# Two weight widths in a gated recurrence: reset gate and z's bias at 32 columns

**Profiler page.** How to read it: one execution, slowest core, us unless ns; L and a number is a source line. 1 busy time by engine, 2 the same in 40 slices (tenths; PEclk the granted TensorE clock), 3 DMA queues, 4 the chain that set the end, 5 groups by cost and what they waited for, 6 DMA issues and landing times.

```text
span 1197.8 us, 32486 instructions
## 1 busy us (share of the span) xinstructions
PE 946.5 (79%) x14196; PEld 571.5 (48%) x14196; DVE 635.8 (53%) x1093; ACT 500.1 (42%) x809; POOL 170.8 (14%) x129
## 2 busy tenths in 40 slices
PE   0188988965799966896799997766898989579777
PEld 0034444443677733554477984333444444334444
DVE  7232535444444437884653223567578685643763
ACT  0154525411544464883643541425222333344743
POOL 6600000000000001121071217200011010100210
PEclk9999999996899987998899998786999999979899
DMA  9150000000000000000523751100000000000001
GB/s 372 33 225 3 3 3 3 4 3 2 2 2 3 3 1 2 4 4 2 207 83 106 214 155 50 36 0 1 1 1 2 2 2 2 2 1 0 3 2 36
DMA packets 24700, 47.27 MB, mean 39 GB/s; under 512 B 2288, under 2 KB 19056, under 8 KB 22896
## 3 DMA queue, kind: packets, MB, share of 16 engines
q1 hardware_dynamic: 19776, 31.00, 6.9%
q0 software_dynamic: 4784, 14.20, 3.9%
HBM read 37.59 MB, written 7.60 MB: 38 GB/s over the span
## 4 chain that ended last, share of the span: by engine, by line
PE 57%; DVE 18%; ACT 12%; issue 6%; POOL 3%; DMA 1%; ACTq 0%; DVEq 0%; SPq 0%; POOLq 0%
PE psum L555 8%; PE psum L873 6%; PE psum L2345 5%; PE psum L1206 5%; PE psum L490 3%; PE psum L1617 3%; PE psum L1626 3%; PE psum L2368 2%; PE psum L807 2%; PE psum L765 2%; PE psum L962 2%; PE psum L1590 2%; POOL arena L1946 2%; PE psum L712 2%; ACT arena L1273 2%
## 5 line engine op out<-in xcount | busy, mean ns | idle before, releaser
L749 POOL TENSOR_TENSOR att<-att,cs 128x1024 f32<-128x1024 f32 x14 | 26.5, 1892 | 667.4 <-DVE att L742 660.3
L873 PE MATMUL psum<-xa,wt 128*128 128x512 f32 x192 | 100.2, 638 | 7.6 <-DVE arena L1018 7.0
L555 PE MATMUL psum<-xa,wt 128*128 128x512 f32 x160 | 80.5, 630 | 5.2 <-ACT arena L2814 2.6
L2345 PE MATMUL psum<-arena,wt 128*128 128x512 f32 x128 | 62.9, 637 | 6.3 <-DVE arena L2411 6.3
L1206 PE MATMUL psum<-arena,wt 128*64 128x64 f32 x1488 | 63.7, 231 | 3.4 <-DVE arena L1337 0.7
L1273 ACT ACTIVATE arena<-psum,small 128x64 f32<-128x64 f32 x126 | 39.6, 314 | 58.7 <-PE psum L1206 52.6
L1206 PEld LDWEIGHTS psum<-arena,wt 128*64 128x64 f32 x1488 | 51.9, 140 | 16.3 <-DVE arena L1337 6.8
L1114 ACT ACTIVATE arena<-psum,cs 128x512 f32<-128x512 f32 x64 | 44.0, 688 | 31.9 <-PE psum L873 27.1
L648 PE MATMUL psum<-cs,arena 128*128 128x128 f32 x16 | 4.4, 432 | 57.8 <-DMA arena<-in_x,arena 57.8
L873 PEld LDWEIGHTS psum<-xa,wt 128*128 128x128 f32 x192 | 32.6, 193 | 33.7 <-issue 20.0
L555 PE MATMUL psum<-ln,wt 128*128 128x512 f32 x80 | 41.7, 675 | 8.6 <-DVE ln L2179 4.8
(11 more groups left out here) (385 smaller groups left out, 2073.6 us busy)
## 6 DMA issues: line engine op xcount, KB each, us to landing
arena<-in_x SPq DMA_DIRECT2D x8, 1024.0 KB, 7.4
wt<-in_w SPq DMA_DIRECT2D x3, 2048.0 KB, 11.6
wt<-in_w SPq DMA_DIRECT2D x1, 3592.0 KB, 19.2
slots_in<-arena SPq DMA_DIRECT2D x1, 2432.0 KB, 10.8
slots_out<-arena SPq DMA_DIRECT2D x19, 128.0 KB, 1.9
arena<-slots_in SPq DMA_DIRECT2D x15, 128.0 KB, 4.2
wt<-in_w SPq DMA_DIRECT2D x1, 1792.0 KB, 9.6
out<-arena SPq DMA_DIRECT2D x4, 256.0 KB, 2.3
```

The lines of the kernel that those rows point to most:

```text
L555: ins = pe.matmul(ps[0:m, 0:rhs.shape[-1]] if len(rhs.shape) == 2 else ps[0:m, :].rearrange("p (a b) -> p a b", b=rhs.shape[-1]), lhs, rhs ...
L749: g.tensor_tensor(at.vz.rearrange("p (n x d) -> p n x d", x=2, d=16), at.vt.rearrange("p (n d) -> p n d", d=16).unsqueeze(2).to_broadcast( ...
L873: pe.matmul(ps, W(name, f * P, (f + 1) * P), part(xa, c), start=True, stop=True).then_inc(*did(f"{name}{c}.{f}"))
L2345: ins = pe.matmul(ps, w(e), part(item_x(i), e), start=b is None and e == 0, stop=e == E2 - 1)
```

**Old kernel.**

| | before |
|---|---|
| median of 3 runs | 1200.23 us (1193.41 to 1209.79) |
| profiled execution | 1199.83 us, span 1197.8 us |
| recurrence's products, first to last start | 307.6 to 423.9 us |
| 307.6 to 424.6 us: PE busy, mean granted clock | 112.17 us, 0.97 |
| the same: PEld, DVE, ACT busy | 92.01, 52.15, 53.07 us |
| L1206 matmuls with the state or r*h | x1488, 63.7 us |
| L1206 matmuls with x | x760, 35.6 us |
| L1216 (z's bias) in 307 to 425 us | x64, 16.6 us |
| L1227 (output product) in 307 to 425 us | x28, 7.9 us |

**Reference program.**

```python
def step(h, inp):
    xz_t, xr_t, xc_t = inp            # x @ Wu*.T + bu*, for all steps
    z = jax.nn.sigmoid(xz_t + h @ Wwz.T + bwz)
    r = jax.nn.sigmoid(xr_t + h @ Wwr.T + bwr)
    c = jnp.tanh(xc_t + h * r @ Ww.T + bw)
    h_new = z * h + (1.0 - z) * c
    return (h_new, h_new)
```

**Patch.** z's bias, one product of 128 weight columns, becomes four of 32. The state's products for r are issued as four of 32 columns instead of two of 64. The state's products for z and c, and all x terms, stay at 64. `tiles` issues one matmul for each `width` columns.

```diff
                     if g == "z":
-                        pe.matmul(psum[:, 2, 0:HW], W("g_zb"), C("halves"), start=True, stop=False)
+                        for j in range(0, P, 32):
+                            pe.matmul(psum[j:j + 32, 2, 0:HW], W("g_zb", j, j + 32), C("halves"), start=True, stop=False)
                     for m in range(2):
                         tiles(g, m, 0, u, GATES[g][0], xa[:, u * B:(u + 1) * B], g != "z", u == 0 and (g != "z" or m == 1), 64)
 
             def h_terms(g, m, k, u, w, src):
-                tiles(g, m, k, u, w, half_of(src, k), False, k == 1 and (g != "z" or m == 1), 64)
+                tiles(g, m, k, u, w, half_of(src, k), False, k == 1 and (g != "z" or m == 1), 32 if g == "r" else 64)
```

**Forecast.** The prediction took a loop of waits, not TensorE's total work, to bound the recurrence, with TensorE ending last only in seven output-product steps. 1200.2 + 0.3 (reset gate) - 1.4 (z's bias) = 1199 us, range 1191 to 1207.

**Outcome.** The edit hardly moved the run time (-0.47%).

The changed kernel takes 1192.18 us (median of 16 runs), the kernel before in the same comparison 1198.32 us: ratio 0.9953, 95% interval 0.9936 to 0.9969, about 6 us faster. The profiled executions have spans of 1197.8 us before and 1190.7 us after.

What follows compares the result with a forecast made beforehand.

Steps and rivals of the forecast that it cites:

- The reset gate would be a tie: Ahead of each recurrence step's first sigmoid: 16 narrow instructions at 14 ns replace eight at 30 ns, 0.21 us either way.
- The small cost that was put into the sum: Reset gate in 31 steps: at 16 ns per instruction, 0.03 us each or 0.9 us; +0.3 us taken in all.
- z's bias would save 0.2 us in seven steps, 1.4 us: Output-product steps: eight quarter-width instructions, four side by side, need about 0.21 us instead of 0.42; elsewhere only idle time grows.
- The sum: Whole kernel: 1200.2 us plus 0.3 for the reset gate less 1.4 for z's bias, 1199 us.
- The way to the slower side: Reset gate: narrow instructions at 30 ns delay r's first half 0.24 us in 31 steps, 7.4 us; about 1207 us.

**Why the prediction was right in its number and incomplete in its reasons.**

**The main cause.** The change is about 6 us faster because it put 1376 more instructions on TensorE ahead of the layer-1 attention, which moved the edges of the instruction packets behind them, and not because the recurrence got faster. The kernel before with its recurrence untouched and only 96 idle-time instructions added took 1192.4 us against 1198.73 (ratio 0.9947); the changed kernel with 160 more, which puts the packets' edges back where they had been, took 1198.32 us (ratio 0.999). TensorE's instructions arrive in packets of 16,384 bytes. In the kernel before, TensorE stood still three times inside runs of narrow matmuls in the layer-1 attention, 1.4 to 2.6 us each with no semaphore to wait for, 256 instructions apart. With 256 idle-time instructions added to the kernel before (1199.25 us), or the 160 to the changed one, it broke off at the same three matmuls. In the changed kernel, in the kernel before with 96 added, and with the reset gate alone narrowed and 128 added (1194.21 us), whose edges all lie 96 instructions from the old place, it broke off nowhere there. That stretch is 35.30 us before and 31.09 us after, 4.2 of the 6 us; over all six traces it is 34.2 to 35.3 us with the breaks and 30.4 to 31.1 us without. The other 2 us are not pinned to one place. The granted clock just behind the recurrence differs (0.86 before, 1.00 after between 424 and 436 us), and the first eight matmuls there took 5.40 us before and 3.70 us after. So do breaks further on: there is one of 1.1 us before and one of 1.8 us after, at different places.

**What the position does not settle.** With 32 instructions added to the kernel before, the three breaks had been expected 16 matmuls earlier. They were gone, and the kernel still took 1197.49 us against 1198.57 (ratio 0.9971, 0.9943 to 0.9998), with a break of 1.8 us further on. Further on, traces of one position also differ: where the changed kernel breaks off at 1047 us, the two kernels with the same edges do not. So the position changes the time, but which edge causes a break is not known.

**Why the attention is hit and the recurrence not.** In the recurrence 128 matmuls take longer than a step of 3.40 us; in the attention 128 matmuls of 64x32 take 1.28 us, while in the kernel before a packet took 0.93 to 1.15 us to land and TensorE went on another 1.44 to 1.48 us later. This explanation fits the rows and was not tested by itself, and it is not enough: counted from the old breaks, the changed kernel's edges lie after 47 and 37 matmuls of two runs of 128 that are whole. The Trainium skill, "Runtime: NRT & Kernel Launch", section "Instruction fetch mechanics", says that an engine's instruction store is refilled in 16 KiB blocks of 256 instructions by a DMA queue of the sequencer's own. By that, the trace agrees: packets of 16,384 bytes, 256 instructions from break to break, and 112 packets for the 28,859 records of TensorE before. The section also calls the cost of crossing a block mostly hidden. The steady steps of the recurrence agree; the three breaks of 1.4 to 2.6 us in the attention differ, and there the measurement decides.

**The reset gate would be a tie.** Right. It was argued that 16 narrow instructions at 14 ns take as long as eight at 30 ns. The chain shows 0.47 us to the first sigmoid where there were 0.48, the 16th matmul starts 0.21 us after the first as was reckoned, and an ordinary step stays at 3.40 us. With the reset gate alone narrowed, both kinds of step were as before. The small cost that was put into the sum, 0.3 us, is not to be seen in them; it shows in one early step, with the granted clock at 0.50, where a step's products with the state take 2.99 us after and 2.77 us before.

**z's bias would save 0.2 us in seven steps, 1.4 us.** The place was right and the size wrong. Ordinary steps gain nothing, as they wait for the new state, and only steps with the output product get shorter; but they went from 4.36 to 4.30 us, 7 x 0.06 = 0.4 us. The eight quarter-width matmuls were taken to run four side by side in 0.21 us; they held TensorE for 0.35 us where the two full ones had held it 0.42. Each four do start within 0.02 us, the second four 0.13 us behind the first. Their own weight loads end after 0.16 us, and the next load waits 0.20 us more with "issue" as its releaser.

**The sum.** About 1 us was forecast and 6 us came. The range held the 1192.18 us only because it was made wide for the spread of the runs before; that is luck, as its reasons did not lead there. The step that is missing is the one outside the recurrence: 688 more pairs of a weight load and a matmul on TensorE were priced in the steps that hold them, and taken to leave everything behind them as it was.

**The way to the slower side** (narrow instructions at 30 ns, 7.4 us more) did not come: the steps did not lengthen.

**What to carry to other kernels.**

A change that alters the number of an engine's instructions moves the edges of all instruction packets behind it, so before a gain or a loss of half a per cent is put down to the change, a control run with the same count modulo 256, padded where the engine idles, tells the two apart. The padding can have an effect of its own: here 160 and 256 added instructions kept the granted clock at 1.00 in the recurrence's first steps, where it had been 0.50, and took 1.9 us off them. In a profile the sign is a run of short matmuls that breaks off in the middle with "issue" as the releaser, at distances of about 126 matmuls; here such a break cost 1.0 to 2.6 us, and 96 harmless instructions ahead removed three of them. A gain of that kind belongs to the position and not to the edit, and the next edit may take it away.

**What the runs showed of the hardware that was not expected.**

- TensorE can stand still with no semaphore to wait for, 256 instructions apart. The three breaks lasted 1.2 to 2.8 us from start to start of the matmuls around them, and in the three traces that have them TensorE went on 1.25 to 1.48 us after a packet had landed.
- Packets follow the count of instructions: 256 x (packets + 2) exceeds TensorE's records by 325 in all three kernels of the old position and by 485 in the three of the new one. The 2 is chosen so that the difference comes out small and positive, as if about two packets were there at the start; not all that TensorE runs is recorded, so this is only consistent with the counts.
- Not every edge inside narrow matmuls causes a break. With the edges moved by 16 matmuls the three breaks vanished, where they had been expected to move along, and a packet had started earlier, ahead of a wait. In another run of 128, the breaks of two kernels whose edges lie 64 instructions apart stood 32 matmuls apart. What decides when a packet starts stays open.
- Eight matmuls of 32 weight columns and 128 columns moving hold TensorE for 0.35 us, where the pitch of narrow matmuls with 64 moving columns had suggested 0.21 us, and two of 128 weight columns for 0.42 us.
